# Fewer products per QR step, and two scatters per tile over rows blanked beforehand

**Profiler page.** How to read it: one execution, slowest core, us unless ns; L and a number is a source line. 1 busy time by engine, 2 the same in 40 slices (tenths; PEclk the granted TensorE clock), 3 DMA queues, 4 the chain that set the end, 5 groups by cost and what they waited for, 6 DMA issues and landing times. The chain is left out here.

```text
span 1782.6 us, 26750 instructions
## 1 busy us (share of the span) xinstructions
PE 1587.1 (89%) x8655; PEld 1070.9 (60%) x8655; DVE 968.0 (54%) x2450; ACT 760.8 (43%) x1433; POOL 532.4 (30%) x615
## 2 busy tenths in 40 slices
PE   6888998689998999999899998844999999999996
PEld 2577875333444444354444434434989899999986
DVE  2456543487687777777778776241333433343332
ACT  1111112247665555555555565402444444444442
POOL 2141002241314352625435251732131313131211
PEclk9999999679999989899999989656999999999998
DMA  4641000334333543647354361629687777778675
GB/s 96 135 128 40 1 1 15 113 104 135 108 125 105 184 163 99 230 115 245 105 193 156 96 210 49 236 93 352 233 283 235 270 247 256 258 244 260 240 240 172
DMA packets 159802, 292.73 MB, mean 164 GB/s; under 512 B 31709, under 2 KB 136637, under 8 KB 152390
## 3 DMA queue, kind: packets, MB, share of 16 engines
q1 hardware_dynamic: 139374, 238.59, 40.7%
q0 software_dynamic: 20320, 52.80, 9.9%
HBM read 196.06 MB, written 94.88 MB: 163 GB/s over the span
## 5 line engine op out<-in xcount | busy, mean ns | idle before, releaser
L1366 DVE TENSOR_REDUCE mx<-ringR 128x1 f32<-128x512 f32 x512 | 343.0, 682 | 90.7 <-PE ringR L1970 88.9
L1049 ACT ACTIVATE PT<-ringS 128x512 f32<-128x512 f32 x512 | 295.5, 595 | 188.9 <-PE ringS L1982 158.7
L1702 DVE TENSOR_TENSOR Gl<-GF,Gh 128x512 fp32r<-128x512 f32 (+1 forms) x171 | 110.6, 650 | 280.8 <-ACT Gh L1174 280.6
L1970 PE MATMUL ringR<-Ks,Qs 108*128 108x512 bf16 x512 | 211.4, 414 | 46.1 <-DVE mx L1366 32.1
L911 POOL DMA_INDIRECT out_y<-et,xg x70 | 118.3, 1690 | 443.1 <-DVE et L1720 415.4
L1918 PE MATMUL ringS<-xn,wt 128*128 128x512 f32 (+1 forms) x1026 | 248.0, 377 | 1.4 <-DVE xn L1693 1.4
L1169 ACT ACTIVATE GF<-ringS,b1s 128x512 f32<-128x512 f32 (+1 forms) x171 | 111.9, 654 | 292.8 <-PE ringS L1920 291.1
L1982 PE MATMUL ringS<-Qs,Ks 111*128 111x512 bf16 x512 | 204.6, 406 | 2.3 <-ACT PT L1049 2.3
L1918 PEld LDWEIGHTS ringS<-xn,wt 128*128 128x128 f32 x1026 | 179.5, 190 | 30.2 <-DVE xn L1693 1.8
L1970 PEld LDWEIGHTS ringR<-Ks,Qs 108*128 108x128 bf16 x512 | 55.4, 109 | 184.4 <-DVE mx L1366 107.6
L1996 PE MATMUL bankO<-PT,Va 128*32 128x512 f32 x1024 | 158.2, 665 | 1.6 <-issue 0.8
(11 more groups left out here) (402 smaller groups left out, 2839.7 us busy)
## 6 DMA issues: line engine op xcount, KB each, us to landing
wt<-split_scratch SPq DMA_DIRECT2D x57, 1824.0 KB, 11.7
split_scratch<-rec SPq DMA_DIRECT2D x36, 608.0 KB, 3.3
Qs<-qk_scratch SPq DMA_DIRECT2D x192, 72.0 KB
qk_scratch<-prt SPq DMA_DIRECT2D x96, 126.0 KB
xr<-slot_scratch SPq DMA_DIRECT2D x16, 704.0 KB, 5.5
xg<-slot_scratch SPq DMA_DIRECT2D x16, 592.0 KB, 3.9
Ks<-qk_scratch SPq DMA_DIRECT2D x32, 216.0 KB
raw<-in_w SPq DMA_DIRECT2D x36, 144.0 KB, 3.5
```

What stands on the lines that cost most here:

```text
L1049: act.activation(PT[:, h % 2, kt, :], shifted_bank(4 * h + kt), ACT.Exp, scale=SCALE)\
L1366: v.tensor_reduce(mx[:, q, s, t:t + 1], R[t % 2][:], AX.X, ALU.max, negate=True).then_inc(S["smax"], 1)
L1970: mm(r, Qs[0:KROWS, h, t * 128:(t + 1) * 128], Ks[0:KROWS, h, :], start=True, stop=True)\
```

**Starting point.**

- time, median of 3: 1779.55 us (1778.65 to 1786.17)
- profiled execution: 1784.51 us, span 1782.6 us, mean granted clock 0.937
- TensorE / VectorE / ScalarE / GpSimd busy: 1587.1 / 968.0 / 760.8 / 532.4 us
- DMA, hardware queue q1: 238.59 MB, 40.7% of 16 engines' span
- DMA, software queue q0: 52.80 MB, 9.9%
- HBM written: 94.88 MB
- scatters to the regions (L861): 128, 985 ns each

**Reference program.**

```python
def reference(x, cond, P, W, b, w_adaln, b_adaln, w_qkv, b_qkv, w_proj, b_proj, w_gate, w1, b1, w2, b2):
    # x (8, 512, 288), cond (8, 288), P (288, 64), 16 heads, 4 experts, top 2, hidden 1152, all float32
    U, _ = qr(P)
    v = silu(cond) @ W.T + b                   # (8, 2016): upper triangle of A
    R = expm(A)                                # A skew-symmetric, (8, 64, 64)
    z = x @ U
    x = x + (z @ R - z) @ U.T
    mod = silu(cond) @ w_adaln + b_adaln       # (8, 6 * 288)
    sh_msa, sc_msa, g_msa, sh_mlp, sc_mlp, g_mlp = split(mod, 6)
    h = ln(x) * (1 + sc_msa) + sh_msa
    x = x + g_msa * (attention(h @ w_qkv + b_qkv) @ w_proj + b_proj)
    xf = ln(x) * (1 + sc_mlp) + sh_mlp
    logits, idx = top_k(xf @ w_gate, 2)
    cw = sum(one_hot(idx) * softmax(logits))   # (4096, 4)
    eo = gelu(xf @ w1[e] + b1[e]) @ w2[e] + b2[e]   # for each expert e
    return x + g_mlp * sum_e cw[:, e] * eo[e]
```

**Change tried.** Three parts. The Householder step has two products in place of four: the sign and the norm are now read from the first columns of the two wide products. The constants that the factorization needs are made first, and the others behind them; one memset moves to VectorE. The six rows of modulation are all computed as the four gate rows were, at steps 18 to 24, with the bias as a 97th row of the first weight chunk; the modulation vectors are then transposes of four of these rows at step 26, and 24 small loads fall away. At step 20 ScalarE's queue starts four DMAs that write one blank row (zero shares, a token number that is out of bounds) over all 16384 rows of the regions. A token then has two places in place of four, and a tile two scatters. An addition into the output whose token number is out of bounds is skipped.

```diff
+MODS_AT = 26
+GATES_AT = (18, 19, 20, 21, 22, 24)
+GATE_OF = (2, 5, 3, 4, 0, 1)
...
-            for k, s in enumerate((0, 1, 3, 4)):
-                for r in range(3):
-                    sp.dma_start(wad2[:, :, k, 32 * r:32 * r + 32], ...
-                    sp.dma_start(bad2[:, k, 32 * r:32 * r + 32], ...
...
+            link(pool.memset(sT[CH:CH + 1], 1.0))
+            pool.memset(sc[:], 0.0).then_inc(S["const"], 1)
...
+            link(pool.memset(pay[:], 0.0))
+            link(pool.memset(pay[:, 0, PI:PI + 1].bitcast(I32), REG))
...
                 for t in range(NT):
-                    for e in range(NE):
-                        pool.indirect_dma_start(out=xs_d, out_offset=bass.IndirectOffsetOnAxis(ap=idx[:, t, e:e + 1], axis=0),
+                    for k in range(2):
+                        pool.indirect_dma_start(out=xs_d, out_offset=bass.IndirectOffsetOnAxis(ap=idx[:, t, k:k + 1], axis=0),
...
+                if k == BLANK_AT:
+                    act.wait_ge(S["const"], 2)
+                    for e in range(NE):
+                        act.dma_start(xs_d[e * REG:(e + 1) * REG, :].rearrange("(r p) c -> p r c", p=128),
+                                      bc(pay[:, 0:1, :], [128, REG // 128, PW])).then_inc(S["blank"], 16)
...
             for j in range(D):
-                act.wait_ge(S["qrG"], j + 1)
-                act.activation(sc[:, 4:5], bank[7][:, 0:1], ACT.Sqrt).then_inc(S["sigma"], 1)
                 act.wait_ge(S["qrD"], j + 1)
                 act.activation(Ms[:], R[0][:, j:j + D + 1], ACT.Copy).then_inc(S["m_sb"], 1)
+                act.wait_ge(S["qrE"], j + 1)
+                act.activation(sc[:, 4:5], R[1][:, j:j + 1], ACT.Sqrt, scale=4.0).then_inc(S["sigma"], 1)
...
             def places(i):
-                v.tensor_tensor(idf[:], msk[:], back[:, i], ALU.mult).then_inc(S["masked"], 1)
-                v.tensor_tensor(idf[:], base[:, i], idf[:], ALU.subtract).then_inc(S["masked"], 1)
-                v.tensor_tensor(idx[:], side_bank(1, ends(i))..., idf[:], ALU.add)
+                for t in range(NT):
+                    v.scalar_tensor_tensor(idf[:, t, :], first[:], float(HALF), ranks[:, t, :], ALU.mult, ALU.add).then_inc(w, 1)
+                v.scalar_tensor_tensor(idf[:], idf[:], 1.0, msk[:], ALU.add, ALU.mult).then_inc(w, 1)
+                v.tensor_reduce(spot[:, 0, :], idf[:], AX.X, ALU.max).then_inc(w, 1)
+                v.tensor_reduce(spot[:, 1, :], idf[:], AX.X, ALU.add).then_inc(w, 1)
+                v.tensor_scalar(idx[:, :, 0], spot[:, 0, :], 1.0, None, ALU.subtract).then_inc(S["idx"], 1)
+                v.scalar_tensor_tensor(idx[:, :, 1], spot[:, 1, :], -1.0, spot[:, 0, :], ALU.add, ALU.subtract).then_inc(S["idx"], 1)
...
+                if k == MODS_AT:
+                    pe.wait_ge(S["gates"], 12)
+                    for s, g in enumerate(MOD_ROW):
+                        for c in range(2):
+                            pe.transpose(bank[5][:, s * 24 + c * 8:s * 24 + c * 8 + 8], gts[:, g, c * 128:c * 128 + 128],
+                                         ident[0:NB, 0:NB])
...
                 pe.wait_ge(S["upd"], j + 1)
-                mm(bank[7][:, 0:1], bc(ident[D:128, D + j:D + j + 1], [D, 128]), X[D:128, j:j + 1], start=True, stop=True)\
-                    .then_inc(S["qrG"], 1)
-                mm(bank[6][0:D, 0:1], bc(halved[:, j:j + 1], [D, D]), X[0:D, j:j + 1], start=True, stop=True)\
-                    .then_inc(S["qrX"], 1)
-                mm(R[0][0:D, j:j + D + 1], bc(twice[:, j:j + 1], [D, D]), X[0:D, j:j + D + 1], start=True, stop=True)\
+                mm(R[0][0:D, j:j + D + 1], bc(ident[0:D, j:j + 1], [D, D]), X[0:D, j:j + D + 1], start=True, stop=True)\
                     .then_inc(S["qrD"], 1)
```

More of the change, by code:

```diff
@@ L64 @@
 LATE = (7, 8)
+MASKED = 13
+BLANK_AT = 20
 PS_UPT, PS_RST, PS_FS, PS_A2, PS_A3, PS_A4, PS_H1, PS_H2, PS_RT = range(1, 10)
@@ L80 @@
 VROW = D // NVF
-MODS_AT = tuple(range(19, 31))
-GATES_AT = (56, 58, 60, 62)
-GATE_OF = (2, 5, 3, 4)
+MODS_AT = 26
+GATES_AT = (18, 19, 20, 21, 22, 24)
+GATE_OF = (2, 5, 3, 4, 0, 1)
+MOD_ROW = (4, 5, 2, 3)
 SQ0 = 32
@@ L123, in build @@
         rank = sb("rank", [128, NT, NE])
-        back = sb("back", [128, NB, NT, NE])
-        base = sb("base", [128, NB, NT, NE])
         tid = sb("tid", [128, NB, NT], I32)
@@ L157, in build @@
         mneg = sb("mneg", [128, D], F32, a)
-        twice = sb("twice", [D, D], F32, a)
         halved = sb("halved", [D, D], F32, a)
@@ L173, in build @@
         UT = sb("UT", [D, C], F32, a)
-        sT = sb("sT", [CH, NCH, NB], F32, a)
+        sT = sb("sT", [CH + 1, NCH, NB], F32, a)
         cT = sb("cT", [CH, NCH, NB], F32, a)
         eT = sb("eT", [CH, NCH, NB], F32, a)
[L177 to L180, removed]
+        wad = sb("wad", [CH + 1, NCH, 6 * C], F32, a)
         modt = sb("modt", [128, NB, 12], F32, a)
-        gts = sb("gts", [NB, 4, C], F32, a)
+        gts = sb("gts", [NB, 6, C + 64], F32, a)
         wts = sb("wts", [CH, 4, NCH, 512], F32, a)
@@ L200, in build @@
         fsb = sb("fsb", [D, NB, NSQ + 1], F32, a)
+        spare = sb("spare", [D, 2368], F32, a)
         Gs = sb("Gs", [D, NB, C], F32, a)
@@ L224, in build @@
         idf = sb("idf", [128, NT, NE], F32, ab)
-        idx = sb("idx", [128, NT, NE], I32, ab)
+        spot = sb("spot", [128, 2, NT], F32, ab)
+        idx = sb("idx", [128, NT, 2], I32, ab)
         QF = sb("QF", [128, 2, T], F32, ab)
@@ L288, in build @@
  p_sq sq_ready rotm p_rot rot_ready rot_out
- qrG qrX qrE qrD sigma m_sb upd at_ps at_sb p_U U_ready UT_ready
+ qrE qrD sigma m_sb upd at_ps at_sb p_U U_ready UT_ready
  wq_split dch pch
@@ L295, in build @@
  gl_ps lgc top g_exp cw_ready
- masked rt_ps idx scat cnt_ps table
+ masked rt_ps idx scat blank cnt_ps table
  w_free w_hi w_lo m1_ps gelu ghi glo m2_ps eb_in eg sadd csel xt_ps xt_hi xt_lo apart""".split()
@@ L457, in _ @@
                 load_wt(n)
-            sp.dma_start(wad[:], w_adaln.rearrange("(t p) n -> p t n", p=CH)).then_inc(S["ld_wad"], 16)
-            sp.dma_start(bad[:], b_adaln.rearrange("(o n) -> o n", o=1)).then_inc(S["ld_wad"], 16)
-            for k, s in enumerate((0, 1, 3, 4)):
-                for r in range(3):
[L462 to L465, removed]
+            sp.dma_start(wad[0:CH], w_adaln.rearrange("(t p) n -> p t n", p=CH)).then_inc(S["ld_wad"], 16)
+            sp.dma_start(wad[CH:CH + 1, 0, :], b_adaln.rearrange("(o n) -> o n", o=1)).then_inc(S["ld_wad"], 16)
             late = [(n, n % NE, LATE[n // NE]) for n in range(len(LATE) * NE)]
@@ L490, in _ @@
             store_unit(*late[-1])
-            sp.wait_ge(S["mods"], 8)
+            sp.wait_ge(S["mods"], 2)
             sp.dma_start(mod_d.rearrange("b p k -> p b k"), modt[:]).then_inc(S["vec_out"], 16)
-            sp.wait_ge(S["gates"], 4)
-            sp.dma_start(gate_d, gts[:]).then_inc(S["vec_out"], 16)
+            sp.wait_ge(S["gates"], 12)
+            sp.dma_start(gate_d, gts[:, 0:4, 0:C]).then_inc(S["vec_out"], 16)
             sp.wait_ge(S["vec_out"], 32)
@@ L527, in load_pay @@
                 if not fixed(i, 0):
-                    wait_apart(sp, S["scat"], i * (NT * NE * 16))
+                    wait_apart(sp, S["scat"], i * (NT * 2 * 16))
                 for t in range(NT):
@@ L674, in _ @@
             load_weights(0, 0, first_expert, (0,))
-            sp.wait_ge(S["scat"], NB * NT * NE * 16)
+            sp.wait_ge(S["scat"], NB * NT * 2 * 16)
             first_row = slot_row(0)
@@ L704, in _ @@
                                     pattern=[[-1, 128]], channel_multiplier=1))
+            link(pool.memset(below[:], -1.0))
+            link(pool.affine_select(out=below[:], in_=below[:], compare_op=ALU.is_gt, fill=0.0, base=0,
+                                    pattern=[[-1, 2 * D]], channel_multiplier=1))
+            link(pool.tensor_copy(mneg[0:D], below[0:D, 0:D]))
+            link(pool.tensor_copy(mneg[D:128], below[D:128, D:128]))
+            link(pool.memset(X[0:D, D:2 * D], 0.0))
+            link(pool.tensor_copy(X[D:128, D:2 * D], ident[D:128, D:128]))
+            link(pool.memset(sT[CH:CH + 1], 1.0))
+            pool.memset(sc[:], 0.0).then_inc(S["const"], 1)
+            pool.wait_ge(S["s_silu"], 2)
+            pool.tensor_tensor(sT[0:CH], cT[:], eT[:], ALU.mult).then_inc(S["s_silu"], 1)
+            pool.wait_ge(S["s_silu"], 3)
             link(pool.tensor_copy(identb[:], ident[:]))
@@ L711, in _ @@
             link(pool.memset(modt[:], 0.0))
[L712 to L717, removed]
             link(pool.tensor_scalar(halved[:], ident[0:D, 0:D], 0.5, None, ALU.mult))
             link(pool.tensor_scalar(i15[:], ident[0:D, 0:D], 1.5, None, ALU.mult))
-            link(pool.memset(X[0:D, D:2 * D], 0.0))
-            link(pool.tensor_copy(X[D:128, D:2 * D], ident[D:128, D:128]))
-            link(pool.memset(vf[:], 0.0))
             link(pool.memset(ltri[:], 1.0))
@@ L743, in _ @@
             pool.wait_ge(S["pch"], chain[0])
```

(113 more changed lines are left out.)

**Outcome.** The kernel now needs 0.55% more time.

The kernel became slower by half a per cent: 1789.71 us (median of 11 runs) against 1780.76 us (11 runs of before), a ratio of 1.0055 with a 95% interval of 1.0038 to 1.0072.

The account below looks back on a forecast made before the run. It took the 64-step factorization chain, mostly TensorE's queue, and the last scatters before the expert phase as bounds. From 1779.5 us, minus 44 (prologue), minus 9 (scatters), plus 5 (blank rows), about 1731 us, range 1712 to 1765.

Parts of the forecast that it names:

- The step that failed: Step 20: the blank rows add 42.5 MB of writes beside loads that the exponential needs; 5 us added.
- strongest way to the other side: Four large DMAs hold ScalarE's instruction stream, factorization stands 100 us or more, about 1830 us; 0.12 for slower by over 0.5%.
- The start: Start of the prologue: TensorE waits 15.2 us for GpSimd's constants; making the needed ones first takes 9 us off.
- Steps 0 to 18: Factorization: two products fewer per step, partly eaten by the square root behind the second wide product; 7 us off.
- The modulation work at steps 18 to 32: Factorization: six rows come back, about 19 us, against twelve groups of modulation products with bias products; counted as even.
- Steps 32 to 63: Factorization: 12 us off from fewer products between squarings, 16 us from gate rows leaving steps 56 to 62.
- The scatters: Before the expert phase: eight fewer scatters in TensorE's wait save 10 us; the longer chain for places gives back 1.

Follow-up runs that it names:

- lighter prologue alone: The changed kernel with four scatters per tile over all rows as before, and no blank rows or blank-row DMAs: 1724.51 us, ratio 0.969 against before.

**Why the prediction was wrong.**

The prediction said 1731 us, faster; the kernel took 1789.71 us against 1780.76 us before, 0.55% slower.

**The step that failed.** The prediction took the blank rows' four DMAs (42.5 MB) for a load on the DMA engines alone, and added 5 us for traffic that they might delay. They cost 73.7 us. The DMA instructions after the first each held ScalarE's instruction stream for 25 to 27 us, 78.39 us for all four, while the queue drained at 350 to 391 GB/s. Every factorization step needs a copy and a square root from ScalarE, so the factorization stood still from step 21 to step 22 (TensorE idle 73.66 us). This is the main cause of the measured outcome, and it was tested from two sides. With the same four DMAs on the same queue but nine steps apart each instruction took 0.38 to 0.45 us and the kernel 1720.71 us; with all four at once but issued by the sync engine that engine was held for 75.72 us and the kernel took 1713.51 us. Bytes and destination were the same in all three, so neither the DMA engines' load nor DRAM is what cost the time. With this one term put right the prediction's sum gives 1800 us; the measured 1790 is lower mainly because the rest of the prologue gained 12 us more than reckoned.

The Trainium skill (Perfetto Trace Analysis, section DMA Instruction — HWDGE) says that the profiled span of such an instruction covers the generation of its descriptors and not the movement of the data, and that the DMA engines may begin before generation is over, particularly if there are more descriptors than fit in the buffer. The trace agrees with the first: the instruction of 0.445 us started a DMA of 10.6 MB, which at 391 GB/s takes 27 us to move. A full buffer would account for the 25 to 27 us of the other three, but no run here shows that it is the buffer.

**The rival was named, at the wrong chance.** The prediction named this very hold as its strongest way to the other side, priced it at 100 us or more (1830 us) and gave slower 0.12. Two things were off. The largest DMA of before was 2 MB, and these are 10.6 MB each, behind one another; an untested size deserved more than 0.12 where a whole chain hangs on the issuing engine. And the trace of before had a small sign of it, on the sync engine's queue, in the timeline of that engine:

```profile
62.00 0.34 SPq L464 DMA_DIRECT2D bad<-in_b_adaln  x1
...
62.74 4.54 SPq L464 DMA_DIRECT2D bad<-in_b_adaln  x1
...
67.69 0.31 SPq L464 DMA_DIRECT2D bad<-in_b_adaln  x1
```

A tiny load (0.1 KB) of this line took 0.31 to 0.34 us to issue before and behind, and 4.54 us in between, when a load of 2 MB and a row of small ones had been issued in the 8 us before and the DMA engines were fully busy. No run tested whether this is the same hold. The price named, 100 us or more, was too high: the whole 42.47 MB take 120 us to move, but the last DMA lets its engine go well before its data has moved, so it was 78 us.

**The start, right in kind, small.** Predicted 9 us from making the needed constants first; the first wide product of step 0 starts at 6.12 us in place of 17.89, 11.8 us, of which some 0.7 are the two products fewer ahead of it.

**Steps 0 to 18, near.** Predicted 7 us from two products fewer in each step, less what the square root takes back that now stands behind the second wide product. Measured 5.6 us: a step without other work starts 2.71 us after the one before in place of 2.91, so of the 0.74 us that the two products had held TensorE only 0.20 come off.

**The modulation work at steps 18 to 32, taken for even.** Leaving the hold out, 5.0 us were gained. On TensorE the six rows take 18.3 us and twelve transposes about 1.3, against 22.8 us of the twelve groups of products with their bias products, which is some 3 us; the two products fewer in each of these 14 steps, at 0.2 us, would be 2.8. How the two share the 5.0 us was not tested.

**Steps 32 to 63, right in kind, too small.** Predicted 12 us from the products fewer and 16 us from the four gate rows that moved away, measured 33.9 us. A step with a gate row took 7.68 us before and one without 3.64, so the four rows are 16.2 us, as predicted; what was too small is the other term. Two steps with one squaring took 7.28 us before and take 6.1 us now, 1.2 us less, where 0.75 us was reckoned. The timeline of TensorE in the changed kernel, the products of one squaring (L1823) with those of a factorization step between them, shows what still limits the pair:

```profile
290.41 1.96 PE L1823 MATMUL ringS<-RR,RT 64*64 64x64 f32 x16 [0.58 <-DVE RT L1251]
292.17 0.42 PE L1837 MATMUL ringR<-X,ident 64*64 64x65 f32 x2
292.52 0.69 PE L1839 MATMUL ringR<-X,ident 64*128 64x65 f32 x2
293.14 1.96 PE L1823 MATMUL ringS<-RT,RR 64*64 64x64 f32 x16
```

Once a pair TensorE waits 0.58 us for VectorE's conditional copies, and otherwise runs through. In sum the prologue up to the last step is 56.3 us shorter without the hold (11.8 + 5.6 + 5.0 + 33.9), against 44 us reckoned; with it, 17.4 us longer. The lighter prologue alone took 1724.51 us against 1779.56 us.

**The scatters, right.** Predicted 10 us from eight scatters fewer ahead of the expert phase, less 1 for the longer chain of the places; TensorE's wait there fell from 34.09 to 24.88 us, 9.2 us. In the total it shows less clearly: with two scatters and no hold the kernel took 1720.71 us (DMAs spread) or 1713.51 us (sync engine), with four scatters and no blank rows 1724.51 us. The first of these reached its first product for q and k 6.0 us later than the last, the second 0.9 us earlier; with that taken out both leave about 10 us for the scatters, an estimate from medians and one profile of each.

**The sum of the changed kernel.** In the profiled executions it is 17.4 us behind before at the last factorization step, 22.1 us at the first product for q and k, 8.5 us at the first rows of the expert phase, and 5.0 us at the end. Of the way back from 22 to 8.5 us, 9.2 us are the shorter wait; the other 4 us, and the 3.5 us in the expert phase, were not taken apart. Profiles of one execution differ by as much: from the first scores to that wait the kernel before took 851.4 us and the one with the lighter prologue alone 841.3 us, with the same number of instructions on TensorE, VectorE, ScalarE and GpSimd and a mean granted clock of 0.91 and 0.93. The profiled execution of before was also 3.8 us slower than its median (1784.51 against 1780.76 us), so the 5.0 us at the end stand for the 9 us between the medians.

**What to carry to other kernels.**

A large DMA is not free for the engine that issues it: behind another large one it holds that engine's whole instruction stream until the queue has room. Issue bulk writes from an engine that no dependency chain needs at that time, or put the pieces as far apart as one takes to drain; these gave back 76 and 69 us here. Look for the hold in the trace you have before you add such DMAs: one small load that took 4.54 us to issue where its like took 0.3 was there to be seen. And read the DMA instruction's own duration in the row of the issuing queue (0.4 or 25 us), since the waits of the other engines only name who waited for whom.

**What the hardware showed unexpectedly.**

One DMA of 10.6 MB, 128 partitions to 4096 rows of 2592 bytes, was issued in 0.38 to 0.45 us when the queue was idle or had all but drained; the next one directly behind it held the issuer for 25 to 27 us. In the changed kernel queue q10 had moved 28.08 MB by 150 us, when ScalarE was let go. So 14.4 of the 42.47 MB were still to be moved when the last instruction ended, and by the same count 14.0 and 14.1 MB of what had been issued when the second and the third did. Bytes alone are not the rule, though: on the sync queue a store of 608 KB behind the four held its engine for another 28.16 us, until at most 4.5 MB were left, which is all that the DMA engines moved from then to 189 us. What sets the room in the queue wasn't tried.

Behind the factorization, the same products had two durations at a granted clock of 1.00, the higher of its two levels (2.4 GHz), in the ten microseconds around them. The timeline of TensorE, first of the kernel that issued the four DMAs from the sync engine and then of the one that had them nine steps apart on ScalarE's queue:

```profile
240.67 0.70 PE L1883 MATMUL ringR<-UT,RT 64*64 64x288 f32 x2
```

```profile
243.70 1.22 PE L1883 MATMUL ringR<-UT,RT 64*64 64x288 f32 x2
```

The changed kernel was like the second (1.22 us), the kernel before and the one with the lighter prologue alone like the first (0.70 us). The stretch from the last step to the first product for q and k is 40.3 us with the long ones in place of 35.6 to 36.0 us, some 4.5 us of the changed kernel's loss. In the ten microseconds behind, the clocks part too, the other way: 0.77 (245 to 255 us) in the first of the two and still 1.00 (248 to 258 us) in the second. Why two kernels fell on the slow side stays open; each profile is one execution.
